# Four layers on one core: the last attention with keys on the partitions, and the scan loop of the first with two sets of remainder banks

**Profiler page.** One profiled execution on the slowest core, in us unless ns is written; L12 is line 12 of the kernel. 1 busy time (PEld: TensorE's weight loads), 2 busy tenths in 40 slices (PEclk: granted clock), 3 DMA queues, 4 the chain that ended last, 5 costly groups with the idle time before them and its releaser, 6 DMA issues. The chain is left out here.

```text
span 4047.8 us, 44465 instructions
## 1 busy us (share of the span) xinstructions
PE 3422.7 (85%) x13910; PEld 2000.5 (49%) x13910; DVE 2407.1 (59%) x3708; ACT 1425.0 (35%) x2750; POOL 413.2 (10%) x364
## 2 busy tenths in 40 slices
PE   0698998998998987999968888767896979898887
PEld 0466666665666534555544445433343434455553
DVE  7699999999999885777743444521002002555552
ACT  0366666666666423343311111111001101444440
POOL 0110101101101132333300000000000000000000
PEclk9999999999999998999979999978998999666668
DMA  0121111111111124334201111001100010000001
GB/s 21 56 74 57 44 67 63 47 67 60 49 68 60 61 74 167 130 121 154 94 19 52 52 52 52 0 15 35 66 0 26 31 57 3 1 0 0 0 0 42
DMA packets 60448, 206.21 MB, mean 51 GB/s; under 512 B 7953, under 2 KB 8466, under 8 KB 47410
## 3 DMA queue, kind: packets, MB, share of 16 engines
q1 hardware_dynamic: 52562, 162.60, 10.7%
q10 hardware_dynamic: 7776, 42.47, 3.0%
HBM read 160.87 MB, written 44.17 MB: 51 GB/s over the span
## 5 line engine op out<-in xcount | busy, mean ns | idle before, releaser
L884 DVE TENSOR_TENSOR_SCAN S<-dt_arena 128x768 f32<-128x768 f32 x256 | 462.7, 1850 | 1.3 <-issue 1.3
L864 DVE TENSOR_TENSOR_SCAN dt_path<-dt_y,dt_floor 128x512 f32<-128x512 f32 x256 | 334.5, 1349 | 37.6 <-ACT dt_y L835 33.1
L825 PE MATMUL ps<-dt_dh,dt_xh 128*128 128x256 f32 x512 | 183.5, 358 | 91.6 <-DVE ps L875 91.6
L845 ACT ACTIVATE dt_arena<-ps 128x256 f32<-128x256 f32 x512 | 202.2, 524 | 125.0 <-PE ps L825 123.1
L1238 PE MATMUL ps<-gla_wo,gla_yT 128*128 128x512 f32 x544 | 239.0, 593 | 0.8 <-ACT gla_yT L1362 0.8
L647 PE MATMUL ps<-XT,dt_wq 128*128 128x512 f32 x512 | 238.2, 609 | 0.0
L656 PE MATMUL ps<-dt_wg,XT 128*128 128x512 f32 x512 | 230.1, 592 | 0.0
L815 PE MATMUL ps<-dt_dh,dt_xh 128*128 128x256 f32 x512 | 168.0, 328 | 23.9 <-POOL dt_dl L796 13.6
L875 DVE SCALAR_TENSOR_TENSOR ps<-dt_path 128x512 f32<-128x512 f32 x256 | 166.8, 697 | 35.5 <-ACT dt_arena L845 25.9
L2159 PE MATMUL ps<-ident,cau_ev 128*128 128x128 f32 x640 | 137.5, 366 | 57.8 <-DVE cau_ev L2203 55.9
L825 PEld LDWEIGHTS ps<-dt_dh,dt_xh 128*128 128x128 f32 x512 | 98.9, 193 | 144.8 <-DVE ps L875 125.4
(11 more groups left out here) (382 smaller groups left out, 6857.1 us busy)
## 6 DMA issues: line engine op xcount, KB each, us to landing
ahead_qk<-dt_ahead SPq DMA_DIRECT2D x80, 256.0 KB, 2.0
gla_qkT<-ahead_qk SPq DMA_DIRECT2D x16, 1280.0 KB, 6.1
ahead_gate<-dt_ahead SPq DMA_DIRECT2D x64, 256.0 KB, 2.2
gla_dec<-gla_g_dram SPq DMA_DIRECT2D x16, 1024.0 KB, 8.2
gla_sg<-ahead_gate SPq DMA_DIRECT2D x16, 1024.0 KB, 10.4
dt_we<-in_moe_w ACTq DMA_DIRECT2D x13, 1024.0 KB, 4.8
pair_w<-in_a_wqkv SPq DMA_DIRECT2D x8, 1536.0 KB, 6.5
dt_wq<-in_a_wq ACTq DMA_DIRECT2D x9, 1024.0 KB, 4.8
```

What stands on the lines that cost most here:

```text
L825: last = pe.matmul(self.b_bank[:, c], a[:, c, x], b[:, j, c], start=False, stop=(c == C - 1 and n == 3), skip_group_check=True)
L845: last = act.activation(to[:, h].rearrange("p (c i) -> p c i", c=C), rest[:, h, :, :, n], ACT.Copy, scale=-1.0)
L864: last = dve.tensor_tensor_scan(self.path[:, h, 1:], self.y[:, h, :], self.floor[:, 0:1].to_broadcast([P, D]), 0.0, ALU.subtract, ALU.subt ...
L884: dve.tensor_tensor_scan(self.track[:, h, :], self.first[:, p % 2, h], self.second[:, p % 2, h], 0.0, ALU.add, ALU.subtract)
```

**Starting point.**

- median of 3 runs: 4049.17 us (4045.85 to 4054.5)
- profiled execution: 4049.61 us, span 4047.8 us
- busy: TensorE, VectorE, ScalarE: 3422.7, 2407.1, 1425.0 us
- scan loop of the first layer, 155 to 1377 us: TensorE 1120.08, VectorE 1127.23, ScalarE 796.58 us busy; granted clock 0.99
- last attention, 3453 to 3964 us: TensorE 453.89, VectorE 295.94, ScalarE 235.83 us busy; granted clock 0.67
- output projection, 3964 to 4034 us: TensorE 7.55 and 52.73 us busy in 16 and 54 us

**Computes.**

```python
def _L3_attn_ref(x, wq, wk, wv, wo):               # n_heads 32, hd 16, T 512, B 2
    q, k, v = (the three products of x, split in heads; rotary on q and k)
    scores = jnp.einsum('bqhd,bkhd->bhqk', xq, xk) * hd ** (-0.5)
    scores = jnp.where(causal[None, None], scores, NEG_INF)
    probs = jax.nn.softmax(scores.astype(jnp.float32), axis=-1)
    out = jnp.einsum('bhqk,bkhd->bqhd', probs, xv).reshape(B, T, C)
    return out @ wo.T
# first layer, step sizes of the linear attention
    dt = jax.nn.softplus(hidden_states @ Win.T + dt_bias)     # 512 inputs, 32 heads
```

**Change tried.** In the scan loop the projections use two PSUM banks, and banks 2 and 3 become a second set for the remainders, used in turn. The signs of the diagonal matrices and of the copied products are turned, so that `steps` is one plain sum of 1024 elements and the remainders are copied without a factor.

In the last attention a group is four heads and one sequence. The products of queries and keys are formed first with queries on the partitions, for the maximum alone (`best`); the negated maximum is transposed (`turn_top`) and put into row 16 of each head's 32 rows of the queries, against ones in the keys (`augment`), so that a second product, with keys on the partitions (`scores`), has the maximum subtracted. The exponentials are then the moving operand of the weighted sum (`weigh`), where a column of ones gives the denominators; the sums are transposed (`turn_o`) and divided. The output projection transposes the attention's output and multiplies by unpadded weights, loaded in the attention's first stage.

```diff
--- before.py
+++ after.py
...
     SLOTS = 4
+    BANKS = 2
...
-        pe.wait_ge(self.copied, i * self.n + u + 1)
-        bank = k.ps[:, s, :]
+        pe.wait_ge(self.copied, i * self.n + u + 1 + self.SLOTS - self.BANKS)
+        bank = k.ps[:, u % self.BANKS, :]
...
-        bank, half = k.ps[:, s, :], P // 2
+        bank, half = k.ps[:, u % self.BANKS, :], P // 2
...
-        self.b_bank = k.ps[:, 6:8, :].rearrange("p b (c h q) -> p (b c) h q", c=2, h=2)
+        self.b_bank = [k.ps[:, b:b + 2, :].rearrange("p b (c h q) -> p (b c) h q", c=2, h=2) for b in (6, 2)]
...
             for n, (a, b) in enumerate(((self.xh, self.dh), (self.xl, self.dh), (self.xh, self.dl), (self.xl, self.dl))):
-                last = pe.matmul(self.b_bank[:, c], a[:, c, x], b[:, j, c], start=False, stop=(c == C - 1 and n == 3), skip_group_check=True)
+                last = pe.matmul(self.b_bank[p % 2][:, c], a[:, c, x], b[:, j, c], start=False, stop=(c == C - 1 and n == 3), skip_group_check=True)
...
-        act.activation(self.y[:].rearrange("p h (c q) -> p c h q", c=C), self.a_bank, ACT.Copy, bias=FLOOR).then_inc(self.p_copied, 1)
+        act.activation(self.y[:].rearrange("p h (c q) -> p c h q", c=C), self.a_bank, ACT.Copy, bias=FLOOR, scale=-1.0).then_inc(self.p_copied, 1)
     def copy_rests(self, act, i, p):
...
-        rest = self.b_bank.rearrange("p c h (i n) -> p h c i n", n=2)
+        rest = self.b_bank[p % 2].rearrange("p c h (i n) -> p h c i n", n=2)
...
-                last = act.activation(to[:, h].rearrange("p (c i) -> p c i", c=C), rest[:, h, :, :, n], ACT.Copy, scale=-1.0)
+                last = act.activation(to[:, h].rearrange("p (c i) -> p c i", c=C), rest[:, h, :, :, n], ACT.Copy)
...
-        for h in range(2):
-            after, before = (self.path[:, h, n:n + D].rearrange("p (c q) -> p c q", c=C) for n in (1, 0))
-            last = dve.scalar_tensor_tensor(self.b_bank[:, :, h, :], after, -1.0, before, ALU.mult, ALU.subtract)
-        last.then_inc(self.step_ready, 1)
+        after, before = (self.path[:, :, n:n + D].rearrange("p h (c q) -> p c h q", c=C) for n in (1, 0))
+        dve.tensor_tensor(self.b_bank[p % 2], after, before, ALU.add).then_inc(self.step_ready, 1)
     def chain(self, dve, i, p):
...
-        dve.wait_ge(self.rest_copied, m + 2)
+        dve.wait_ge(self.rest_copied, m + 3)
...
+                pe.wait_ge(ahead.copied, KV0 * ahead.n + ahead.SLOTS)
...
     with k.stage("cau") as st:
-        V = st.sb("V", [P, TT, D])
+        V = k.S[:]
+        wo = st.sb("wo", [P, C, D])
...
+                        for j, dst, by in ((0, QT, scale), (1, KT, 1.0)):
...
+        O = st.sb("O", [P, TT, D])
         with k.stage("cau2") as s2:
+            HP = 32
+            G = HB * NB
+            SLOTS = 4
+            SCORES, SMALL, SUMS = 4, 6, 7
+            CHUNKS = ((0,), (1,), (2, 3))
...
+                    def best(g, qt):
+                        i, b = where(g)
+                        n = 2 * (TB * g + TB - 1 - qt)
+                        q = slice(b * L + qt * P, b * L + (qt + 1) * P)
+                        for a in range(4):
+                            rows = slice(HP * a, HP * (a + 1))
...
+                                pe.wait_ge(best_used, n + a // 2 - 1)
+                            pe.matmul(k.ps[:, a, 0:(qt + 1) * P], QT[rows, i, q], KT[rows, i, b * L:b * L + (qt + 1) * P], start=True, stop=True)
+                        for a in range(4):
+                            last = pe.matmul(k.ps[:, a, qt * P:(qt + 1) * P], identb[:], maskb[:], start=False, stop=True, skip_group_check=True)
+                            if a % 2:
+                                last.then_inc(best_ps, 1)
+                    def turn_top(g):
+                        pe.wait_ge(best_used, 2 * TB * (g + 1))
...
+                        for qt in range(TB):
+                            last = pe.transpose(k.ps[:, SMALL, qt * P:(qt + 1) * P], top[:, g % 2, qt].rearrange("p a j -> p (a j)"), k.ident[:])
+                        last.then_inc(small_ps, 1)
...
+                    def scores(g, s):
+                        (i, b), (c, hp), n = where(g), divmod(s, 2), 6 * g + s
+                        if s == 0:
+                            pe.wait_ge(q_ready, g + 1)
+                        if n:
+                            pe.wait_ge(e_done, n)
+                        at = 0
+                        for kb in CHUNKS[c]:
+                            N = L - kb * P
+                            for h in range(2):
+                                rows = slice(HP * (2 * hp + h), HP * (2 * hp + h + 1))
+                                pe.matmul(k.ps[:, SCORES + h, at:at + N], KT[rows, i, b * L + kb * P:b * L + (kb + 1) * P],
+                                          qa[rows, g % 2, kb * P:L], start=(at == 0), stop=True, skip_group_check=True)
+                            at += N
+                        at = 0
+                        for kb in CHUNKS[c]:
+                            for h in range(2):
+                                last = pe.matmul(k.ps[:, SCORES + h, at:at + P], maskb[:], identb[:], start=False, stop=True, skip_group_check=True)
+                            at += L - kb * P
...
+                    def weigh(g, c):
+                        n = 6 * g + 2 * c
+                        if c == 0:
+                            pe.wait_ge(staged, g + 1)
+                            if g:
+                                pe.wait_ge(o_copied, g)
+                        pe.wait_ge(e_done, n + 2)
+                        at = 0
+                        for kb in CHUNKS[c]:
+                            N = L - kb * P
+                            for a in range(4):
+                                last = pe.matmul(k.ps[HP * a:HP * (a + 1), SUMS, kb * P:L], vs[:, g % 2, kb, a, :],
+                                                 ev[:, (n + a // 2) % SLOTS, a % 2, at:at + N],
+                                                 start=(kb == 0), stop=(kb == TB - 1), skip_group_check=True)
+                            at += N
...
+                    for qt in reversed(range(TB)):
+                        best(0, qt)
+                    turn_top(0)
+                    for g in range(G):
+                        more = g + 1 < G
+                        scores(g, 0)
+                        if more:
+                            best(g + 1, 3)
+                        scores(g, 1)
+                        if more:
+                            best(g + 1, 2)
+                        scores(g, 2)
+                        weigh(g, 0)
+                        scores(g, 3)
+                        if more:
+                            best(g + 1, 1)
+                        scores(g, 4)
+                        if more:
+                            best(g + 1, 0)
+                        scores(g, 5)
+                        weigh(g, 1)
+                        if g:
+                            turn_o(g - 1)
+                        if more:
+                            turn_top(g + 1)
+                        weigh(g, 2)
+                    turn_o(G - 1)
...
+                    def best(g, qt):
+                        n = 2 * (TB * g + TB - 1 - qt)
+                        for h in range(2):
+                            dve.wait_ge(best_ps, n + h + 1)
+                            dve.tensor_reduce(top[:, g % 2, qt, 2 * h:2 * h + 2, HD3], k.ps[:, 2 * h:2 * h + 2, 0:(qt + 1) * P], AX.X, ALU.max,
+                                              negate=True).then_inc(best_used, 1)
+                    def augment(g):
+                        i, b = where(g)
+                        dve.wait_ge(small_ps, top_unit(g) + 1)
...
+                            dve.wait_ge(sc_ps, 6 * (g - 1))
+                        dve.tensor_tensor(qa[:, g % 2, :], QT[:, i, b * L:(b + 1) * L], k.ps[:, SMALL, :], ALU.add).then_inc(small_used, 1)
+                        dve.drain().then_inc(q_ready, 1)
+                    def divide(g):
+                        i, b = where(g)
+                        sums = k.ps[:, SMALL, :].rearrange("p (t a j) -> p t a j", t=TB, a=4)
+                        dve.wait_ge(small_ps, o_unit(g) + 1)
+                        dve.reciprocal(r[:, g % 2], sums[:, :, :, HD3])
...
+                        dve.tensor_tensor(O[:, b * TB:(b + 1) * TB, i * 4 * HD3:(i + 1) * 4 * HD3].rearrange("p t (a j) -> p t a j", a=4),
+                                          sums[:, :, :, 0:HD3], r[:, g % 2].unsqueeze(3).to_broadcast([P, TB, 4, HD3]),
+                                          ALU.mult).then_inc(small_used, 1)
...
+                    dve.drain()
+                    for qt in reversed(range(TB)):
+                        best(0, qt)
+                    augment(0)
+                    for g in range(G):
+                        if g + 1 < G:
+                            for qt in reversed(range(TB)):
+                                best(g + 1, qt)
+                        if g:
```

(184 more changed lines are left out.)

9 lines of the change are left out of this document (1 added, 8 removed).

**After the run.** New time over old: 0.9418, so faster.

The changed kernel takes 3814.34 us (median of 4 runs, 3798.95 to 3821.74) against 4047.51 us for the kernel before beside it, 233 us less: a ratio of 0.9418, 95% interval 0.9382 to 0.9453. The profiled execution has a span of 3818.6 us against 4047.8.

What follows compares the result with a forecast made beforehand. VectorE was taken to set the pace of the scan stretch and TensorE that of the last attention. Savings of 35 (scan), 70 (attention) and 30 us (output projection) sum to 135, giving 3910 us, 8 in 10 between 3790 and 4035.

Steps and rivals of the forecast that it cites:

- the attention's term: Last attention, 511 us with TensorE setting its pace: 440 us expected after the change, 70 us saved.
- the scan loop's: Scan stretch, where VectorE sets the pace: 35 us saved, by a cheaper step, less idling and a possible small projection stall.
- the price of a group of four heads: Last attention: 38 us a group at half clock, about 20 at full, so 610 or 320 us for 16 groups.
- the price of the old score products: Last attention: two 384-column score products take 1.58 us at half clock, 2.06 ns a column, giving 21 us a group.
- might overlap: Last attention: four heads on separate row strips might overlap and make its time less; no size given.
- The 440 us forecast for the stage: Last attention: 440 us, taken with fewer waits and a clock like that of the kernel before.
- The clock: forecast to stay as it was: Last attention: a granted clock like the 0.67 of before was assumed in the 440 us.
- The way to a slower kernel that the prediction named: Products with 32 rows keep TensorE at half clock throughout: attention 610 us, kernel about 4080 us; chance of slower 0.14.
- The step: Scan stretch: two 697 ns operations become one of 1206 ns, saving 0.1 to 0.2 us a pair, 13 to 25 us.
- the 20 us of waiting that the second set of banks was to remove: Scan stretch: the step runs before remainders are copied, so perhaps 20 of its 30.7 us idle goes.
- Output projection: forecast 30 us saved: Output projection: halved products plus 32 transposes cut TensorE's 53 us to about 33; most of a 12 us gap goes.
- the gap: Output projection: a 12 us gap, most of which goes as it no longer waits for its weights.

**Why the prediction was right, and where its sizes were off.**

The forecast was 3910 us and the kernel took 3814.34, towards the fast end of the stated 3790 to 4035. The change saved 233 us where 135 were forecast: the attention's term was 113 us too small, and the scan loop's, 19 us too large, made up for a little of it.

The main cause of the 233 us, of which 183.5 fell in the attention, is that the four heads' products for the maximum, and the four heads' weighted sums, stand next to one another in four different strips of TensorE's array and run side by side. With the same products for the maximum separated by a mask each (a 128x128 bf16 product that adds the causal mask), the kernel takes 4186.47 us instead of 3814.34, slower than the 4047.51 us of before; with all products for the maximum in one row strip it takes 4137.89 us. With the weighted sums in one column strip, where they also write over one another, it takes 3885.21 us. The Trainium skill says so of small matmuls ("TensorE: Matmul & The Clock Gate", Part 3, Packing small matmuls): those in different row or column strips run concurrently, with a measured 3.07 times for four of 32 rows. The runs here agree and show somewhat more: four products of 512 columns at half clock took 7.12 us in one row strip against 2.02 us in four, 3.5 times.

**Attention: forecast 70 us saved, measured 183.5.** The mechanism, that TensorE sets the pace and that the change swaps transposes for a second set of score products, was right. The mis-sized term was the price of a group of four heads, 38 us at half clock and 20 at full, against 28.2 and 17.5 measured. The forecast took the price of the old score products, 2.06 ns a column, for all new ones. That was the price of two heads side by side: two products of 512 columns take 2.01 us at half clock, and one alone 2.00. It held for the new score products, which still come in pairs (10.4 us a group at half clock against 10.5 forecast). The products for the maximum, in fours, cost 5.5 us instead of 10.5, and the weighted sums 4.8 instead of 10. That four strips "might overlap" was named and left out of the sum, although the trace of before could have hinted at it: there, at full clock, two 512-column score products took 1.06 us together, and one 512-column product of the output projection, with all 128 rows, took 0.86. The 440 us forecast for the stage was also not what these prices give at a clock of 0.67: that is some 466 us (an estimate, with 0.66 of the time at 38 us a group and 0.34 at 20).

**The clock: forecast to stay as it was, measured 0.81 instead of 0.67.** At a clock of 0.67, that is two thirds of the time at half clock, the measured prices give about 374 us for 16 groups (an estimate: 0.66 of the time at 28.2 us a group and 0.34 at 17.5), and the changed kernel's groups took 321 us (3447.5 to 3769.0). So some 50 of the 183.5 us came with the clock. Some 90 came with the four products abreast (466 less 374 us), and the other 40 or so with the swap itself, in which TensorE's idle time fell from 57 to 25 us. All three are estimates. The clock moved with the order and place of the products in the runs too: 0.51 with the maxima in one row strip, 0.53 with masks between them, 0.96 with the sums in one column strip. What sets it stays open; with smaller numbers in the queries and nothing else changed, it was 0.85 instead of 0.81. The way to a slower kernel that the prediction named, half clock throughout, is what the first two of these runs show, at 4137.89 and 4186.47 us; there the products had also lost their neighbours.

**Scan loop: forecast 35 us saved, measured 15.7** in the profiled runs, and 17.8 when the scan loop was changed alone (ratio 0.9956, 0.9940 to 0.9973). Two terms were too large. The step, the sum of neighbours that VectorE forms once a pair, was priced by listed durations, two of 697 ns against one of 1206. The two overlap and take 1.30 us together, and the new one takes 1.29 us on average, 1.23 most often. All of VectorE's busy time in the loop fell by 7.5 us (1127.23 to 1119.76), where 13 to 25 were forecast. And the 20 us of waiting that the second set of banks was to remove moved for the most part: VectorE's idle before the step fell by 24 us over the loop, but 15 us more came up before the scan right behind it, which needs the same copies, and 2 us before the next path scan, so that some 7 us were saved.

**Output projection: forecast 30 us saved, measured 31.3.** TensorE's 128 traced products of 0.43 us, 55 us, became 64, 27.5 us, with transposes between them, and the gap at its start fell from 8.5 to 1.1 us with the earlier load of the weights. The forecast had put the gap at 12 us; TensorE was busy 7.55 of 16 us there.

**What to carry to other kernels.**

Small fp32 products are cheap only in company: put products that use 32 of the 128 rows, or 32 of the columns, next to one another in different strips, four in a row, and let nothing that uses the whole array stand between them (a bf16 mask of 128 rows is the case measured). Before multiplying the price of an operation read from a timeline, ask how many ran side by side in that row. A wait that is lifted from one instruction is saved only if the next instruction on that engine doesn't wait for the same thing.

**What the runs showed of the hardware that was not expected.**

One product of 32 rows and 512 columns, two in two strips and four in four strips took 2.00, 2.01 and 2.02 us at half clock: up to three neighbours cost 0.02 us. A single 128x128 bf16 product between them, 0.22 us by itself, took all of that away. And the granted clock of the attention moved between 0.51 and 0.96 with the order and place of the products; with the weighted sums in one column strip a group took 23.8 instead of 17.5 us at full clock, some 100 us over 16 groups, and the kernel lost only 71 us, as its clock rose from 0.81 to 0.96.
